# The copy of a tile's gather indices moves from GpSimd to VectorE, in two graph layers

## The chip, the cores and the metric

One core of a Trainium2 chip runs the whole kernel. The metric is device time in microseconds of one execution, as the median of several runs of the same program. Names used below: TensorE is PE in the profile, VectorE is DVE, ScalarE is ACT, GpSimd is POOL, SyncE (which issues plain DMAs) is SP.

## What is computed

Two layers of a graph network on 6250 nodes with 256 features and 106250 edges, sorted by their target `dst`. Each layer adds a graph part, a linear attention ("mix") and a mixture of eight experts to the nodes. Cut to the graph parts:

```python
# layer 0: mean over the neighbours
seg_sum = segment_sum(nodes[senders], receivers, num_segments=6250)
h_neigh = seg_sum / maximum(counts, 1.0)[:, None]
out = concatenate((nodes, h_neigh), axis=1) @ W_left + b_left + nodes @ W_right
# layer 1: softmax attention over the neighbours
scores = h[src] @ a_s + h[tgt] @ a_t
ex = exp(scores - segment_max(scores, tgt)[tgt])
agg = segment_sum(h[src] * (ex / segment_sum(ex, tgt)[tgt])[:, None], tgt)
```

So for every edge one row of a table (the nodes in layer 0, `h` in layer 1) has to be fetched by its index `src`, and rows of the same target have to be added.

## The kernel before

The nodes are cut into 50 tiles of 125, two tiles to a pair, 25 pairs. For each tile a window of 18 x 128 = 2304 consecutive edges is held that contains all its edges: `srcw` (the indices of the rows to fetch, 18 columns per tile) and `relw` (the target within the tile). A tile's gather is 18 indirect DMAs, each of 128 rows, from a table in HBM (`xtab` in layer 0, `htab` in layer 1) into one half of `ring`. Even tiles use half 0, odd tiles half 1. The DMAs read their indices from `idx`, which also has two halves, 128x18 each.

VectorE builds a one-hot of the window (`hot`, 128x2250, from `relw` and `iota`) and TensorE multiplies it with the gathered rows, which adds the rows of each target. In layer 0 that is `segment_sums` (line 1059), and the product needs only `hot` and the rows. In layer 1 VectorE itself reads the gathered rows first: `maxima` (line 2077) takes the score column of the rows into `hk`, multiplies the one-hot with it (line 2086) and reduces it (line 2090). TensorE turns the result (`turn_max`, line 1860), VectorE makes the shift from it (`shift`), TensorE spreads it (`shift_row`), ScalarE makes the exponentials (`edge_exp`, line 1980, into `big`, which lies in `kT_all`), VectorE masks them (`edge_weights`, line 2108), and TensorE forms the sums (`weighted_sums`, line 1871).

Work is software-pipelined by hand: `pipeline` (line 293) calls a `body(j, front, post, ahead)` on each engine for j = 0 to 24. Body j runs the eight experts of pair j, the front of pair j + 1 (its sums, norms, router) in the gaps between experts, and, where `ahead` is set (j = 0 to 22), the one-hots of pair j + 2. Pairs 0 and 1 are prepared ahead of the loop: pair 0 is gathered in the stage before each layer (`gather_x(pool, 0)` and `gather_h(pool, 0)`), pair 1 in the layer's run-in. Every engine runs its own instructions in the order in which they are written, and waits on semaphores.

GpSimd does nothing in the two layers but gather. `gather_x` (line 712) and `gather_h` (line 1537) wait, for tile t, until the sums of tile t - 2 are through (`b_seg`, `c_agg`), copy the tile's indices into `idx`, wait for this copy with `wait_apart` (which issues a one-element add, line 241), and issue the 18 DMAs. VectorE's order in a body of layer 1 is the one in lines 2236 to 2272: `add_input`, `one_hot(j + 2, 0)`, `maxima(j + 2, 0)`, `combine(j + 1)`, expert 0, ..., expert 3, `one_hot(j + 2, 1)`, `maxima(j + 2, 1)`, expert 4, and so on. In layer 0 (lines 1426 to 1455) it is `norm_x2`, `mean(j + 1)`, `one_hot(j + 2, 0)`, expert 0, `extras`, `one_hot(j + 2, 1)`, expert 1.

Many semaphores of layer 0 are used again in layer 1 under new names (`again`); GpSimd clears them at the start of the stage before layer 1 (line 1562).

Of the kernel before, what the change touches and what calls it, by code (L numbers as in the profile page):

```python
# [27 lines left out]
NT = N // T  # L28
PAIRS = NT // 2
TP = 2 * T  # L30
CH = 18
# [43 lines left out]
def gps_kernel(nc, a, out):  # L75
    ctx = ExitStack()
    with ctx:
# [235 lines left out]
        windows = sem("windows_loaded")  # L313
# [392 lines left out]
        dsb = kT_all[:, 0:512].rearrange("p (q d) -> p q d", q=4)  # L706
        gsb = kT_all[:, 512:1536].rearrange("p (q d) -> p q d", q=4)
        b_idx = sem("b_idx")
        b_rows = [sem("b_rows_gathered_0"), sem("b_rows_gathered_1")]
        b_seg = sem("b_segment_sums")  # L710

        def gather_x(pool, i):

            for u in range(2):
                t = i * 2 + u
                wait(pool, b_seg, t - 1)
                wait(pool, b_rows[u], 16 * CH * i)
                pool.tensor_copy(idx[:, u, :], srcw[:, bass.ds(t * CH, CH)]).then_inc(b_idx, 1)
                wait_apart(pool, b_idx, t + 1)
                for c in range(CH):  # L720
                    pool.indirect_dma_start(  # L721
                        ring16[:, u, c, 0:2 * D], None, xtab,
                        bass.IndirectOffsetOnAxis(ap=idx[:, u, c:c + 1], axis=0)).then_inc(b_rows[u], 16)
# [5 lines left out]
        with nc.Block() as block:  # L729
            @block.gpsimd  # L730
            def _(pool):
                wait_apart(pool, windows, 32 * NT)
                gather_x(pool, 0)
                for u in range(2):
                    wait_apart(pool, b_rows[u], 16 * CH)

            @block.vector
            def _(dve):
                dve.memset(dsb, 0.0).then_inc(f_copied, 1)
                dve.wait_ge(f_copied, 1)  # L740
                for h in range(2):
                    r = slice(HD0 * h, HD0 * h + HD0)
                    dve.tensor_scalar(dsb[r, :, r], ps[6][r, :].rearrange("p (q d) -> p q d", q=4)[:, :, r],
                                      1.0 / N, None, ALU.mult).then_inc(f_copied, 1)
                dve.wait_ge(f_product, 1)
                for g in range(2):
                    dve.tensor_copy(gsb[:, 2 * g:2 * g + 2, :].rearrange("p q d -> p (q d)"), ps[g][:, :])\
                        .then_inc(f_copied, 1)
                dve.wait_ge(f_product, 2)
                dve.tensor_tensor(WL[:, 0:KD, :], WL[:, 0:KD, :], ps[2][:, :].rearrange("p (k d) -> p k d", k=KD),  # L750
                                  ALU.add).then_inc(f_copied, 1)
                n = [0]

                def f_step(ins):
                    n[0] += 1
                    ins.then_inc(f_steps, 1)
                    dve.wait_ge(f_steps, n[0])


                dve.wait_ge(windows, 32 * NT)  # L760
                f_step(dve.tensor_copy(relw[:, :], dstw))

                for l in range(2):
                    g_, b_, be_, m_, v_ = (bnc[:, l, v, :] for v in range(5))
                    f_step(dve.tensor_scalar(v_, v_, BN_EPS, None, ALU.add))
                    inverse_root(dve, f_step, bnt[:, l, 0, :], v_, bnt[:, l, 1, :])
                    f_step(dve.tensor_tensor(bn[:, l, 0, :], bnt[:, l, 0, :], g_, ALU.mult))
                    f_step(dve.tensor_tensor(bnt[:, l, 1, :], b_, m_, ALU.subtract))
                    f_step(dve.tensor_tensor(bnt[:, l, 1, :], bnt[:, l, 1, :], bn[:, l, 0, :], ALU.mult))
                    f_step(dve.tensor_tensor(bn[:, l, 1, :], bnt[:, l, 1, :], be_, ALU.add))  # L770

                inverse_root(dve, f_step, hbound[:, :], fl[:, 3:4], fl[:, 2:3])
                f_step(dve.tensor_tensor(hbound[:, :], hbound[:, :], fl[:, 3:4], ALU.mult))
                f_step(dve.tensor_scalar(hbound[:, :], hbound[:, :], 1.51, 1.0, ALU.mult, ALU.add))
                f_step(dve.tensor_scalar(nbound[:, :], hbound[:, :], -1.0, None, ALU.mult))
                rel3 = relw[:, :].rearrange("p (t c) -> p t c", t=NT)
                f_step(dve.tensor_tensor(rel3, rel3, col(thr[:, :], CH), ALU.subtract))
                f_step(dve.tensor_scalar(ge, relw[:, :], 0.0, None, ALU.is_ge))
                f_step(dve.tensor_scalar(lt, relw[:, :], float(T), None, ALU.is_lt))
                f_step(dve.tensor_tensor(ge, ge, lt, ALU.mult))  # L780
                dve.tensor_reduce(fl[:, 0:1], ge, AX, ALU.add).then_inc(f_found, 1)
                dve.wait_ge(s_match, 1)
                f_step(dve.tensor_scalar(fl[:, 1:2], ps[7][:, 0:1], float(E), None, ALU.not_equal))
                f_step(dve.tensor_scalar(fl[:, 2:3], fl[:, 1:2], -1.0, 1.0, ALU.mult, ALU.add))

                f_step(dve.tensor_scalar(relw[:, :], relw[:, :], fl[:, 2:3], fl[:, 1:2], ALU.mult, ALU.subtract))
                f_step(dve.tensor_copy(flag[:, :], fl[0:1, 1:2]))

            @block.tensor
            def _(pe):  # L790
                pe.wait_ge(f_copied, 3)
                for q in range(4):
                    last = pe.matmul(ps[q // 2][:, (q % 2) * D:(q % 2) * D + D], dsb[:, q, :], woutT[:, q, :],
                                     start=True, stop=True)
                last.then_inc(f_product, 1)
                pe.wait_ge(f_copied, 5)
                for k in range(KD):
                    for q in range(4):
                        last = pe.matmul(ps[2][:, k * D:k * D + D], wqkv0[:, q, k * P:k * P + P], gsb[:, q, :],
                                         start=(q == 0), stop=(q == 3))  # L800
                last.then_inc(f_product, 1)
                pe.wait_ge(f_found, 1)
                pe.matmul(ps[7][:, 0:1], ones[:, :], fl[:, 0:1], start=True, stop=True).then_inc(s_match, 1)

            @block.sync
            def _(sp):
                sp.wait_ge(f_product, 2)
                for w, name in ((W1, "L0_ffn_W1"), (W2, "L0_ffn_W2")):
                    sp.dma_start(w[:, :, :, :], a[name].rearrange("e (k p) d -> p e k d", p=P))\
                        .then_inc(load_experts0, 16)  # L810
# [188 lines left out]
        with nc.Block() as block:  # L999
# [294 lines left out]
            def _(dve):  # L1294
                POST_STEPS = NORM_STEPS + ROOT_STEPS

                def one_hot(i, u):
                    t = i * 2 + u
                    wait(dve, b_seg, t - 1)
                    dve.tensor_tensor(hot[:, u, :, :], col(relw[:, bass.ds(t * CH, CH)], T),  # L1300
                                      mid(iota[:, :], CH), ALU.is_equal).then_inc(b_hot, 1)
# [181 lines left out]
        c_xT = again(b_xT)  # L1483
        c_base = again(b_base)
        c_idx = again(b_idx)
        c_rows = [sem("c_rows_gathered_0"), sem("c_rows_gathered_1")]
        c_hot = again(b_hot)
        c_xb = again(b_xb)
# [39 lines left out]
        BALL_STEPS = ROOT_STEPS + 10  # L1528
        TOP_STEPS = 18
        m_max = sem("m_k_max")  # L1530
        m_e = sem("m_k_exp")
        m_t = sem("m_k_turned")
        m_c = sem("m_k_turned_copied")
# [3 lines left out]
        def gather_h(pool, i):  # L1537

            for u in range(2):
                t = i * 2 + u  # L1540
                wait(pool, c_agg, t - 1)
                wait(pool, c_rows[u], 16 * CH * i)
                pool.tensor_copy(idx[:, u, :], srcw[:, bass.ds(t * CH, CH)]).then_inc(c_idx, 1)  # L1543
                wait_apart(pool, c_idx, t + 1)
                for c in range(CH):
                    pool.indirect_dma_start(  # L1546
                        ring[:, u, c, :], None, htab,
                        bass.IndirectOffsetOnAxis(ap=idx[:, u, c:c + 1], axis=0)).then_inc(c_rows[u], 16)

        with nc.Block() as block:  # L1550
# [10 lines left out]
            def _(pool):  # L1561
                for semaphore in reused:
                    pool.sem_clear(semaphore)
                gather_h(pool, 0)
                for u in range(2):
                    wait_apart(pool, c_rows[u], 16 * CH)

            @block.vector
            def _(dve):
                dve.memset(zeros[:, 0:P], 0.0).then_inc(m_copied, 1)  # L1570
                dve.memset(ctxs, 0.0).then_inc(m_copied, 1)
                dve.tensor_reduce(fl[:, 0:1], kT_all[:, :], AX, ALU.max).then_inc(m_max, 1)
# [249 lines left out]
        with nc.Block() as block:  # L1822
# [237 lines left out]
            def _(dve):  # L2060
                def steps(semaphore, before):
# [6 lines left out]
                        dve.wait_ge(semaphore, before + done[0])  # L2068
                    return step

                def one_hot(i, u):
                    t = i * 2 + u
                    wait(dve, c_P, t - 1)
                    dve.tensor_tensor(hot[:, u, :, :], col(relw[:, bass.ds(t * CH, CH)], T),
                                      mid(iota[:, :], CH), ALU.is_equal).then_inc(c_hot, 1)
# [244 lines left out]
```

## Time and profile before

| what | value |
|---|---|
| time, median of 3 runs (lowest, highest) | 3748.0 us (3744.66, 3749.24) |
| profiled execution: span from the first to the last instruction | 3741.3 us |
| TensorE matmul busy in the span | 3201.7 us (86%) |
| VectorE | 2413.8 us (65%) |
| GpSimd | 2120.2 us (57%) |
| ScalarE | 1274.6 us (34%) |
| index copies of GpSimd, layer 0 (line 718) | 50, mean 211 ns |
| index copies of GpSimd, layer 1 (line 1543) | 50, mean 1236 ns |
| gather DMAs on GpSimd, layer 0 / layer 1 | 900, mean 1054 ns / 900, mean 1121 ns |

The span is that of one execution taken with the profiler; the page gives no other time for it, so the median of the runs stands beside it. Busy shares are means over the whole span. The kernel has stages with different limits, so shares of a stage are read from windows, and which wait ends last from the chain of waits and the engines' timelines. In a timeline an entry in square brackets is the time that the engine stood idle before the instruction, and what ended it. A busy TensorE is not a TensorE at its peak, and times on GpSimd are rough.

### The profile page before, as it was taken

How to read it: one execution, taken by the hardware profiler on the slowest of the kernel's cores; microseconds unless marked ns; L12 is line 12 of the kernel's file. 1: busy time of each engine (PE TensorE's matmuls, PEld its weight loads, DVE VectorE, ACT ScalarE, POOL GpSimd, SP SyncE). 2: the span in 40 equal slices, each digit the busy share in tenths (PEclk: the TensorE clock that was granted, in tenths of full speed). 3: DMA queues.
4: the chain of work that ended last, by engine and by line, in shares of the span. 5: the costliest groups of instructions: out<-in, count | busy, mean ns of one | idle time of the engine just before them, and what ended most of it. 6: DMA issues, size and time to landing. Idle time of an engine off the chain costs nothing. (4 is left out here: it accounts for less than half of the span.)

```text
span 3741.3 us, 53255 instructions
## 1 busy us (share of the span) xinstructions
PE 3201.7 (86%) x14540; PEld 2607.9 (70%) x14540; DVE 2413.8 (65%) x6254; ACT 1274.6 (34%) x3021; POOL 2120.2 (57%) x2093
## 2 busy tenths in 40 slices
PE   1888379999999999999997657888888888888888
PEld 1444258888888888888886646777777777777777
DVE  2777446565656565656553456787878787878784
ACT  0455023333333333333332123343333333333332
POOL 0222476666666565656530367777777777676760
PEclk7999689999999999999999578999999898989899
DMA  4222333333333333333320323333333333333330
GB/s 141 69 69 71 110 113 102 109 102 107 106 104 108 103 109 100 110 100 111 99 69 25 110 73 101 85 98 90 97 91 97 90 98 91 97 90 95 90 95 9
DMA packets 221505, 349.71 MB, mean 93 GB/s; under 512 B 61646, under 2 KB 163480, under 8 KB 221461
## 3 DMA queue, kind: packets, MB, share of 16 engines
q0 software_dynamic: 86400, 236.97, 22.4%
q1 hardware_dynamic: 135061, 112.22, 10.1%
q8 instruction: 20, 0.33, 0.0%
q14 instruction: 24, 0.20, 0.0%
HBM read 297.80 MB, written 51.25 MB: 93 GB/s over the span
## 5 line engine op out<-in xcount | busy, mean ns | idle before, releaser
L1546 POOL DMA_INDIRECT ring<-htab,idx x900 | 1009.0, 1121 | 267.6 <-issue 267.1
L721 POOL DMA_INDIRECT ring<-xtab,idx x900 | 948.4, 1054 | 270.7 <-issue 270.2
L1250 ACT ACTIVATE h<-ps,bn 128x250 f32<-128x250 f32 x800 | 401.8, 557 | 933.4 <-PE ps L1055 748.9
L1876 PE MATMUL ps<-ring,kT_all 128*125 128x257 f32 x1800 | 437.8, 405 | 48.4 <-DVE kT_all L2111 48.4
L1876 PEld LDWEIGHTS ps<-ring,kT_all 128*125 128x125 f32 x1800 | 360.5, 202 | 121.0 <-DVE kT_all L2111 58.6
L2025 ACT ACTIVATE h<-ps,cols 128x250 f32<-128x250 f32 x400 | 160.7, 468 | 775.4 <-PE ps L1920 774.8
L1939 PE MATMUL ps<-W,h 128*125 128x256 f32 x1600 | 415.7, 409 | 6.1 <-ACT h L2025 6.1
L1920 PE MATMUL ps<-uT,W 128*128 128x250 f32 x1600 | 397.8, 397 | 0.0
L1055 PE MATMUL ps<-h,W 128*128 128x250 f32 x1600 | 372.6, 375 | 18.4 <-ACT h L1250 18.4
L1183 PE MATMUL ps<-Wo,h 128*125 128x256 f32 x1600 | 380.4, 381 | 3.8 <-ACT h L1250 1.2
L1055 PE MATMUL ps<-uT,W 128*128 128x250 f32 x1600 | 379.1, 379 | 1.8 <-ACT h L1250 1.8
L1920 PEld LDWEIGHTS ps<-uT,W 128*128 128x128 f32 x1600 | 327.6, 206 | 46.0
L1939 PEld LDWEIGHTS ps<-W,h 128*125 128x125 f32 x1600 | 315.0, 203 | 63.0 <-ACT h L2025 15.5
L1055 PEld LDWEIGHTS ps<-h,W 128*128 128x128 f32 x1600 | 301.5, 190 | 58.7 <-issue 25.0
L1183 PEld LDWEIGHTS ps<-Wo,h 128*125 128x125 f32 x1600 | 298.0, 187 | 55.6 <-ACT h L1250 13.9
L1055 PEld LDWEIGHTS ps<-uT,W 128*128 128x128 f32 x1600 | 295.2, 191 | 37.3 <-ACT h L1250 2.5
L1378 DVE SCALAR_TENSOR_TENSOR acc<-ps,wE,acc 125x256 f32<-125x256 f32 x300 | 131.1, 478 | 243.0 <-PE ps L1183 242.4
L1543 POOL COPY idx<-srcw 128x18 int32 (+1 forms) x50 | 61.8, 1236 | 370.9 <-PE ps L1876 221.8
L1985 ACT ACTIVATE kT_all<-ps,ring 128x125 f32<-128x125 f32 x900 | 235.6, 420 | 87.0 <-PE ps L1869 87.0
L1068 PE MATMUL ps<-ring,hot 128*125 128x512 f16 x900 | 209.5, 388 | 48.2 <-DVE hots L1305 34.8
L2090 DVE TENSOR_REDUCE lay<-kT_all 128x125 f32<-128x2250 f32 x50 | 217.0, 4340 | 1.7
L1305 DVE TENSOR_REDUCE hots<-hot 128x125 f16<-128x2250 f16 x50 | 216.3, 4327 | 1.7
(308 smaller groups left out, 4172.7 us busy)
## 6 DMA issues: line engine op xcount, KB each, us to landing
ring<-xtab,idx POOLq DMA_INDIRECT x900, 2.8
ring<-htab,idx POOLq DMA_INDIRECT x900
htab<-hrow SPq DMA_DIRECT2D x25, 252.0 KB
nslow_d<-zeros SPq DMA_DIRECT2D x25, 250.0 KB
xin<-in_x SPq DMA_DIRECT2D x50, 125.0 KB
xtab<-ring SPq DMA_DIRECT2D x50, 125.0 KB
xnT_d<-xT SPq DMA_DIRECT2D x50, 125.0 KB, 3.6
base<-nslow_d SPq DMA_DIRECT2D x25, 250.0 KB
```

What stands on the lines that cost most here:

```text
L721: pool.indirect_dma_start(ring16[:, u, c, 0:2 * D], None, xtab, bass.IndirectOffsetOnAxis(ap=idx[:, u, c:c + 1], axis=0)).then_inc(b_rows[ ...
L1055: last = pe.matmul(ps[bank][:, m * D:m * D + TP], w[:, e, k, m * P:m * P + P], rhs[:, k, :], start=(k == 0), stop=(k == KD - 1))
L1068: pe.matmul(ps[u][0:T, :], hot[:, u, c, :], ring16[:, u, c, 0:2 * D], start=(c == 0), stop=(c == CH - 1))
L1183: last = pe.matmul(ps[4 + e % 2][0:T, u * D:u * D + D], h2[:, k, u * T:u * T + T], Wo[:, e, k, :], start=(k == 0), stop=(k == KD - 1))
L1250: act.activation(target[:, m, :], ps[bank][:, m * D:m * D + TP], ACT.Relu, bias=bn[:, layer, 1, 2 * e + m:2 * e + m + 1], scale=bn[:, laye ...
L1305: dve.tensor_reduce(hots[:, u, :], hot[:, u, :, :].rearrange("p c d -> p d c"), AX, ALU.add)\
L1546: pool.indirect_dma_start(ring[:, u, c, :], None, htab, bass.IndirectOffsetOnAxis(ap=idx[:, u, c:c + 1], axis=0)).then_inc(c_rows[u], 16)
L1876: last = pe.matmul(ps[u][0:T, 0:D + 1], big[:, u, c, :], ring[:, u, c, 0:D + 1], start=(c == 0), stop=(c == CH - 1))
L1920: last = pe.matmul(ps[bank][:, m * D:m * D + TP], W1[:, e, k, m * P:m * P + P], uT[:, k, :], start=(k == 0), stop=(k == KD - 1))
L1939: last = pe.matmul(ps[4 + e % 2][0:T, u * D:u * D + D], src[:, k, u * T:u * T + T], W2[:, e, k, :], start=(k == 0), stop=(k == KD - 1))
L1985: act.activation(big[:, u, c, :], ps[3][:, P:P + T], ACT.Exp, bias=ring[:, u, c, D + 1:D + 2]).then_inc(c_E, 1)
L2090: dve.tensor_reduce(vm[:, u, :], big[:, u, :, :].rearrange("p c d -> p d c"), AX, ALU.max)\
```

## The change

The copy of a tile's indices is taken out of `gather_x` and `gather_h` and issued by VectorE at the head of `one_hot` (new function `keep_indices`), for pairs 1 to 24 in both layers. For pair 0 VectorE copies both tiles' indices in the stage before the layer. GpSimd waits for the copy's semaphore, then issues the DMAs as before. New semaphores (`b_seen`, `c_seen`) count GpSimd's one-element adds, and in the stage before layer 1 VectorE first waits until GpSimd has cleared the reused semaphores (`m_clear`). The wait for the gather two tiles back moves with the copy.

```diff
--- before.py
+++ after.py
@@ -706,6 +706,7 @@
         dsb = kT_all[:, 0:512].rearrange("p (q d) -> p q d", q=4)
         gsb = kT_all[:, 512:1536].rearrange("p (q d) -> p q d", q=4)
         b_idx = sem("b_idx")
+        b_seen = sem("b_idx_seen")
         b_rows = [sem("b_rows_gathered_0"), sem("b_rows_gathered_1")]
         b_seg = sem("b_segment_sums")
 
@@ -714,9 +715,8 @@
             for u in range(2):
                 t = i * 2 + u
                 wait(pool, b_seg, t - 1)
-                wait(pool, b_rows[u], 16 * CH * i)
-                pool.tensor_copy(idx[:, u, :], srcw[:, bass.ds(t * CH, CH)]).then_inc(b_idx, 1)
-                wait_apart(pool, b_idx, t + 1)
+                wait(pool, b_seen, t)
+                wait_apart(pool, b_idx, t + 1).then_inc(b_seen, 1)
                 for c in range(CH):
                     pool.indirect_dma_start(
                         ring16[:, u, c, 0:2 * D], None, xtab,
@@ -736,6 +736,9 @@
 
             @block.vector
             def _(dve):
+                dve.wait_ge(windows, 32 * NT)
+                for u in range(2):
+                    dve.tensor_copy(idx[:, u, :], srcw[:, u * CH:(u + 1) * CH]).then_inc(b_idx, 1)
                 dve.memset(dsb, 0.0).then_inc(f_copied, 1)
                 dve.wait_ge(f_copied, 1)
                 for h in range(2):
@@ -1294,8 +1297,15 @@
             def _(dve):
                 POST_STEPS = NORM_STEPS + ROOT_STEPS
 
+                def keep_indices(i, u):
+                    t = i * 2 + u
+                    wait(dve, b_rows[u], 16 * CH * i)
+                    dve.tensor_copy(idx[:, u, :], srcw[:, bass.ds(t * CH, CH)]).then_inc(b_idx, 1)
+
                 def one_hot(i, u):
                     t = i * 2 + u
+                    if not isinstance(i, int) or i > 0:
+                        keep_indices(i, u)
                     wait(dve, b_seg, t - 1)
                     dve.tensor_tensor(hot[:, u, :, :], col(relw[:, bass.ds(t * CH, CH)], T),
                                       mid(iota[:, :], CH), ALU.is_equal).then_inc(b_hot, 1)
@@ -1483,6 +1493,7 @@
         c_xT = again(b_xT)
         c_base = again(b_base)
         c_idx = again(b_idx)
+        c_seen = again(b_seen)
         c_rows = [sem("c_rows_gathered_0"), sem("c_rows_gathered_1")]
         c_hot = again(b_hot)
         c_xb = again(b_xb)
@@ -1528,6 +1539,7 @@
         BALL_STEPS = ROOT_STEPS + 10
         TOP_STEPS = 18
         m_max = sem("m_k_max")
+        m_clear = sem("m_semaphores_cleared")
         m_e = sem("m_k_exp")
         m_t = sem("m_k_turned")
         m_c = sem("m_k_turned_copied")
@@ -1539,9 +1551,8 @@
             for u in range(2):
                 t = i * 2 + u
                 wait(pool, c_agg, t - 1)
-                wait(pool, c_rows[u], 16 * CH * i)
-                pool.tensor_copy(idx[:, u, :], srcw[:, bass.ds(t * CH, CH)]).then_inc(c_idx, 1)
-                wait_apart(pool, c_idx, t + 1)
+                wait(pool, c_seen, t)
+                wait_apart(pool, c_idx, t + 1).then_inc(c_seen, 1)
                 for c in range(CH):
                     pool.indirect_dma_start(
                         ring[:, u, c, :], None, htab,
@@ -1561,12 +1572,16 @@
             def _(pool):
                 for semaphore in reused:
                     pool.sem_clear(semaphore)
+                carry(pool).then_inc(m_clear, 1)
                 gather_h(pool, 0)
                 for u in range(2):
                     wait_apart(pool, c_rows[u], 16 * CH)
 
             @block.vector
             def _(dve):
+                dve.wait_ge(m_clear, 1)
+                for u in range(2):
+                    dve.tensor_copy(idx[:, u, :], srcw[:, u * CH:(u + 1) * CH]).then_inc(c_idx, 1)
                 dve.memset(zeros[:, 0:P], 0.0).then_inc(m_copied, 1)
                 dve.memset(ctxs, 0.0).then_inc(m_copied, 1)
                 dve.tensor_reduce(fl[:, 0:1], kT_all[:, :], AX, ALU.max).then_inc(m_max, 1)
@@ -2068,8 +2083,15 @@
                         dve.wait_ge(semaphore, before + done[0])
                     return step
 
+                def keep_indices(i, u):
+                    t = i * 2 + u
+                    wait(dve, c_rows[u], 16 * CH * i)
+                    dve.tensor_copy(idx[:, u, :], srcw[:, bass.ds(t * CH, CH)]).then_inc(c_idx, 1)
+
                 def one_hot(i, u):
                     t = i * 2 + u
+                    if not isinstance(i, int) or i > 0:
+                        keep_indices(i, u)
                     wait(dve, c_P, t - 1)
                     dve.tensor_tensor(hot[:, u, :, :], col(relw[:, bass.ds(t * CH, CH)], T),
                                       mid(iota[:, :], CH), ALU.is_equal).then_inc(c_hot, 1)
```

## Rows read from the trace of the kernel before

**Rows 1.** Windows: busy us per engine (instructions), clock, DMA; one pair of layer 0, one of layer 1.

```profile
1120.95:1182.63 61.68, 60.70 (x301) 50.99 (x300) 36.27 (x97) 21.14 (x45) 38.89 (x40) 1.00 0.35 106
2929.25:2990.67 61.42, 53.64 (x232) 44.82 (x232) 48.67 (x114) 23.51 (x65) 43.46 (x41) 0.92 0.35 94
```

**Rows 2.** Chain of waits in layer 1: start us, us, what.

```profile
2959.01 7.83 PE ps L1876 x36
...
2967.10 2.23 POOL idx L1543
...
2971.04 0.95 POOL ring L1546
...
2987.33 0.94 POOL ring L1546
```

**Rows 3.** VectorE's timeline, a body of layer 1 (start us, us, instruction, idle before).

```profile
2931.45 2.50 DVE L2074 TENSOR_TENSOR hot<-relw,iota 128x2250 f16<-128x2250 f32 x1
2936.57 0.24 DVE L2081 TENSOR_SCALAR hk<-ring,hbound 128x18 f32<-128x18 f32 x1 [2.63 <-DMA ring<-htab,idx]
...
2964.09 2.49 DVE L2074 TENSOR_TENSOR hot<-relw,iota 128x2250 f16<-128x2250 f32 x1
2966.50 0.23 DVE L2081 TENSOR_SCALAR hk<-ring,hbound 128x18 f32<-128x18 f32 x1
...
2992.88 2.50 DVE L2074 TENSOR_TENSOR hot<-relw,iota 128x2250 f16<-128x2250 f32 x1
```

**Rows 4.** VectorE's timeline, body 0 of layer 1.

```profile
2240.51 2.50 DVE L2074 TENSOR_TENSOR hot<-relw,iota 128x2250 f16<-128x2250 f32 x1
2255.69 0.23 DVE L2081 TENSOR_SCALAR hk<-ring,hbound 128x18 f32<-128x18 f32 x1 [12.68 <-DMA ring<-htab,idx]
...
2284.26 2.49 DVE L2074 TENSOR_TENSOR hot<-relw,iota 128x2250 f16<-128x2250 f32 x1
```

**Rows 5.** Timeline of VectorE and GpSimd in the stage before layer 0.

```profile
417.69 1.10 DVE L780 TENSOR_TENSOR kT_all<-kT_all 128x900 f32<-128x900 f32 x1
417.79 1.04 POOL L241 TENSOR_TENSOR nothing<-nothing 1x1 f32<-1x1 f32 x1
...
418.98 0.99 POOL L721 DMA_INDIRECT ring<-xtab,idx  x1 [0.15 <-issue]
```

**Rows 6.** DMA issues (page): count, median us from issue to landing.

```profile
ring<-xtab,idx POOLq DMA_INDIRECT x900, 2.8
```

**Rows 7.** TensorE's timeline, body 0 of layer 1.

```profile
2262.89 0.57 PE L1864 MATMUL ps<-ident,lay 128*125 128x128 f32 x1 [13.83 <-DVE lay L2090]
2263.26 3.47 PE L1920 MATMUL ps<-uT,W 128*128 128x250 f32 x8
```

**Rows 8.** VectorE's timeline, run-in of layer 1 (pair 1).

```profile
2173.65 2.49 DVE L2074 TENSOR_TENSOR hot<-relw,iota 128x2250 f16<-128x2250 f32 x1
...
2195.67 0.45 DVE L2081 TENSOR_SCALAR hk<-ring,hbound 128x18 f32<-128x18 f32 x1
...
2204.97 2.49 DVE L2074 TENSOR_TENSOR hot<-relw,iota 128x2250 f16<-128x2250 f32 x1
...
2222.39 0.24 DVE L2081 TENSOR_SCALAR hk<-ring,hbound 128x18 f32<-128x18 f32 x1 [5.23 <-DMA ring<-htab,idx]
```

**Rows 9.** Timeline, start of the stage before layer 1.

```profile
2061.32 0.17 DVE L1570 MEMSET zeros<- 128x128 f32 x1 [7.37 <-PEq L999]
...
2064.42 0.20 POOL L1543 COPY idx<-srcw 128x18 int32<-128x18 int32 x1 [149.12 <-issue]
```

**Rows 10.** Timelines of VectorE and TensorE, a pair of layer 0.

```profile
1134.82 2.49 DVE L1300 TENSOR_TENSOR hot<-relw,iota 128x2250 f16<-128x2250 f32 x1
...
1190.43 4.05 PE L1068 MATMUL ps<-ring,hot 128*125 128x512 f16 x18
```

**Rows 11.** Timelines of VectorE and TensorE, run-in of layer 0 (pair 1).

```profile
487.91 2.50 DVE L1300 TENSOR_TENSOR hot<-relw,iota 128x2250 f16<-128x2250 f32 x1
...
513.57 6.71 PE L1068 MATMUL ps<-ring,hot 128*125 128x512 f16 x18 [9.47 <-DMA ring<-xtab,idx]
```

## Prediction

> **What bounds the kernel now.** I read the stretches first, because the kernel runs two layers of 25 pairs of tiles one after the other and each has its own limit. In layer 0 a pair takes 61.68 us and TensorE is busy for 60.70 of them at a granted clock of 1.00; in layer 1 a pair takes 61.42 us, TensorE is busy for 53.64 and VectorE for 48.67 [rows 1]. So layer 0 is TensorE's, and layer 1 belongs to no single engine: something there is a loop of waits.
>
> The chain of waits shows that loop [rows 2]. The weighted sums of an even tile end, GpSimd copies the indices of the even tile after it (2.23 us), then issues that tile's 18 gather DMAs, one every (2987.33 - 2971.04) / 13 = 1.253 us, and VectorE goes on when the rows have landed. Layer 1 therefore already stands on the gather of the even tile. What matters is how early that gather is released: the copy sits at 2967.10, in the middle of one body, and the rows are wanted in the next.
>
> VectorE's timeline of one body shows where they are wanted [rows 3]. The one-hot of the even tile starts at 2931.45; the next instruction, `hk` in `maxima`, reads the gathered rows and starts at 2936.57 after a wait of 2.63 us for the DMA. The one-hot of the odd tile starts at 2964.09 and its `hk` follows 2.41 us later with no wait. The next body's one-hot starts at 2992.88: 61.43 us per body. Body 0 of layer 1 is the row to keep in mind: there the gather came late, and `hk` waited 12.68 us [rows 4].
>
> **The change, part by part.** It takes one 128x18 copy per tile off GpSimd and puts it on VectorE, at the head of `one_hot`. VectorE executes in program order, so a gather can't begin before VectorE has reached that tile's one-hot. In layer 1 the instruction that needs the gathered rows is the one right behind the one-hot. The whole gather, which ran beside half a body of other work, then stands between two neighbouring instructions of VectorE.
>
> *The copy itself.* No row has it on VectorE. The nearest is `hk`, 128x18 as well, at 0.24 us [rows 3]; I take 0.24. Below it can't be under 0; above, GpSimd's 2.23 for the same copy [rows 2] is the bound, but that copy ran while VectorE held a long instruction, so I stay with 0.24. The rows show GpSimd dearer than VectorE for it. The Trainium skill, GPSIMD Engine Reference, section Key points, says that VectorE is about twice as fast for elementwise work; the rows agree in direction. By that rule alone the kernel would gain; the sum below goes the other way, because the place of the copy outweighs its price.
>
> *From the copy to usable rows.* Right behind the copy VectorE runs the one-hot (2.50 us). A GpSimd instruction that starts under such a two-input VectorE instruction is held until it ends: the one-element add that `wait_apart` issues lasted 1.04 us under a tensor_tensor that ended at 418.79, and the first gather DMA then started at 418.98, 0.19 us after it [rows 5]. This add still stands ahead of the DMAs in the changed kernel. So: 2.50 + 0.19 + 17 x 1.253 (21.3) + 2.8 from the last issue to its landing [rows 6] = 26.8 us, and 27.0 with the copy. If the one-hot did not hold GpSimd, it would be 24.4.
>
> *One body of layer 1 afterwards.* Even tile: 27.0 from the start of its copy to `hk`, instead of 5.1. From there to the odd tile's one-hot I take 28.57 from body 0 [rows 4], where VectorE and TensorE had also waited long, rather than the 27.52 of [rows 3]; the difference of 1.05 is TensorE coming back slowly (the first eight matmuls after its wait of 13.83 us took 3.47 us [rows 7]). Odd tile: 27.0 instead of 2.41. From its `hk` to the next one-hot 2992.88 - 2966.50 = 26.4. Sum 27.0 + 28.6 + 27.0 + 26.4 = 109.0 against 61.4, so 47.6 us more. Nothing else queued can fill these waits: VectorE stands at `hk`, so the adds of the experts behind it stand too; TensorE stands at the transpose of the maxima and then at the PSUM banks that those adds free; ScalarE stands at TensorE. VectorE's own new wait, for the gather two tiles back, costs nothing: the maxima of that tile have used those rows long before. GpSimd's new waits hold back the 18 DMAs behind them and nothing else; that is the wait counted here.
>
> *How many.* Bodies 0 to 22 gather ahead (23 of them). Bodies 1 to 22: 22 x 47.6 = 1047. Body 0 had waited already, 15.18 from one-hot to `hk` [rows 4], so it pays 11.8 + 24.6 = 36.
>
> *Start of layer 1.* Pair 1 is gathered in the run-in: its copy moves from the release by the sums of tile 0 to the one-hot at 2173.65, so `hk` comes at about 2200.7 instead of 2195.67; the odd tile's one-hot moves from 2204.97 to 2210, its `hk` from 2222.39 to 2210 + 27.0 + 1.5 for one more long VectorE instruction that falls into this gather (it can hold GpSimd for 0 to 2.5 us) = 2238.5 [rows 8]. That is 16 us.
>
> *The stage before layer 1.* VectorE must now wait until GpSimd has cleared the reused semaphores. It started at 2061.32, GpSimd was through at 2064.42 [rows 9]; with the add and two copies 3.7 us, on VectorE's path, which that stage follows. In the stage before layer 0 VectorE copies both tiles' indices at once while GpSimd issues the same 36 DMAs in a row: 0.
>
> *Layer 0.* The one-hot isn't followed by a consumer on VectorE: the sums are TensorE's, one body later. From the even tile's one-hot at 1134.82 the copy and two gathers on GpSimd take 0.24 + 2.50 + 0.19 + 17 x 1.253 + 1.25, up to 2.5 more for the second one-hot, 0.35 and 17 x 1.253 + 2.8, some 52.4 us: landing at 1187.2, and the odd tile's sums start at 1190.43 [rows 10]. The cover is 3 us per pair; I cost these at 0. If it were gone, each microsecond over would cost 22 us. Only the first pair pays: pair 1 is now gathered from the one-hot at 487.91 on, after the whole front of pair 0. Even tile landed at 514.9 + 1.5, odd tile at 539.4, and its sums waited for the DMA already, until 513.57 [rows 11]: 26 us.
>
> **Sum:** 1047 + 36 + 16 + 4 + 26 = 1129 us. The profiled execution's span is 3741.3 us, 6.7 below the median of 3748.0, which holds what lies around the span; the difference is added to the median: 4877 us.
>
> **The rivals.**
>
> *The copy leaves the loop (faster).* In the chain the copy costs 2.23 us per pair [rows 2]. If VectorE reached the copy before GpSimd is released, 2.23 - 0.24 would be saved in 23 bodies: 46 us, 3702 us. It decides at VectorE's arrival. Against it: GpSimd is released at 2967.10, VectorE reaches the next even one-hot at 2992.88, 26 us later [rows 2, 3]. The rule on elementwise work in the Trainium skill's GPSIMD Engine Reference (Key points) is the reason one would expect this. 1 in 100.
>
> *Only one of the two waits is paid.* If TensorE had enough queued work to cover the odd tile's wait, a body would be 109.0 - 24.6 = 84.4: 22 x 23 + 12 + 16 + 4 + 26 = 564, 4312 us. For it: TensorE is busy 53.64 us per body [rows 1]. Against: its queue stops at a transpose that needs the maxima, in both halves. 4 in 100.
>
> *TensorE's clock stays down.* With two idle stretches of some 25 us per body it could sit at 1.2 GHz, the lower level, throughout. Its 53.64 us at 0.92 [rows 1] become 98.7 at 0.5; with the 50 us of idle 149 per body, 22 x 87.6 + 82 = 2009, 5757 us. Against: after 13.83 us of idleness the first eight matmuls were slow, and the whole stretch from `hk` to the next one-hot was 1.05 us longer, no more [rows 3, 4, 7]. 3 in 100.
>
> **How the numbers follow.** The forecast has 0.91, the rivals 0.01, 0.04 and 0.03, and 0.01 is left for no change. The range is the forecast's own: if the one-hot holds nothing, 2.4 us per tile fall away, 2 x 2.4 x 23 = 112; if the slow return of TensorE costs up to three times the 1.05 us in each half, that is 5 per body, 115 more. From 4877 this gives 4765 to 4992, rounded to 4760 and 4990; a layer 0 that loses 3 us per pair (66) is inside. A measurement of this kernel can tell about 0.2% from no change. Faster by more 0.01, within 0.01, slower 0.98.
>
> **What would show it.** In the changed profile: a body of layer 1 of some 109 us; `hk` waiting about 24 us for the DMA in both halves; TensorE's waits at the transpose of the maxima near 25 us each; gathers that start right behind the one-hot, with no GpSimd copy; layer 0 still at 61.7 us per pair, with gathers that begin about 10 us later; the second sums of pair 1 near 539 us. Wrong would be: `hk` waiting in one half only, a TensorE waiting for the gather in layer 0, or matmuls at half speed through whole bodies.

## The result, and the profile after

The changed kernel takes 4859.4 us (median of 4 runs, 4859.2 to 4861.8), the kernel before 3746.3 in the same comparison: a ratio of 1.297, with a 95% interval of 1.296 to 1.299. The forecast was 4877. The profiled execution's span is 4857.6 us, 1116.3 more than before.

Windows of the changed kernel first (one pair of layer 0, then two bodies of layer 1; columns as in [rows 1]):

```profile
1162.74:1224.42 61.68, 60.70 (x302) 51.00 (x301) 36.44 (x100) 21.13 (x45) 39.09 (x38) 1.00 0.36 106
3619.55:3726.96 107.41, 54.10 (x232) 45.40 (x232) 48.62 (x115) 23.51 (x63) 38.80 (x38) 0.74 0.20 54
3726.96:3835.68 108.72, 53.80 (x232) 45.17 (x232) 48.64 (x115) 23.51 (x63) 38.80 (x38) 0.74 0.20 53
```

Against [rows 1] the pair of layer 0 is the same to 0.01 us. The bodies of layer 1 have the same work (TensorE 54 us, VectorE 48.6) in 107.4 and 108.7 us instead of 61.4: all that came is idle time. No engine is busy for longer by more than 0.5 us; GpSimd even has less (38.8 for 43.5), as its DMA issues average 0.95 us instead of 1.12. In the kernel before, some of them fall beside a two-input VectorE instruction of 2.50 us and last up to 2.86 us.

VectorE's timeline of a body, from the even tile's `hk` over the odd tile to the next body's copy:

```profile
3619.55 0.23 DVE L2103 TENSOR_SCALAR hk<-ring,hbound 128x18 f32<-128x18 f32 x1 [24.23 <-DMA ring<-htab,idx]
...
3648.51 0.16 DVE L2089 COPY idx<-srcw 128x18 int32 x1
3648.59 2.49 DVE L2096 TENSOR_TENSOR hot<-relw,iota 128x2250 f16<-128x2250 f32 x1
3675.37 0.23 DVE L2103 TENSOR_SCALAR hk<-ring,hbound 128x18 f32<-128x18 f32 x1 [24.29 <-DMA ring<-htab,idx]
...
3700.16 0.17 DVE L2089 COPY idx<-srcw 128x18 int32 x1
```

GpSimd's timeline of the gather between that copy and that `hk`:

```profile
3648.76 2.37 POOL L241 TENSOR_TENSOR nothing<-nothing 1x1 f32<-1x1 f32 x1 [31.03 <-DVE idx L2089]
3651.28 0.96 POOL L1557 DMA_INDIRECT ring<-htab,idx  x1
3652.55 0.95 POOL L1557 DMA_INDIRECT ring<-htab,idx  x1 [0.31 <-issue]
...
3672.54 0.95 POOL L1557 DMA_INDIRECT ring<-htab,idx  x1 [0.30 <-issue]
```

These two fences read together are the whole case. The copy ends, GpSimd's add is released and lies under the one-hot until 3651.13 (2.37 us for one element); the first DMA issues 0.20 us after the one-hot's end; the 18th issues 17 x 1.251 = 21.3 us later; the rows are usable 2.83 us after that. VectorE, which had finished its one-hot at 3651.08, waits 24.29 us. In the kernel before, the odd tile's gather ran beside the first half of the body (first DMA at 2939.82, last at 2963.14) and the even tile's beside the second half (from 2969.74 on), and the waits were 0 and 2.63 [rows 3].

The waits of the changed kernel over the span (engine, line, waited for: us in total, times, longest):

```profile
...
POOL nothing L241 <- DVE idx L2089: 1424.3, 48, 65.0
PE ps L1879 <- DVE lay L2112: 1239.8, 50, 26.7
...
DVE hk L2103 <- DMA ring<-htab,idx: 1138.2, 48, 24.4
```

The same two waits of TensorE and VectorE in the kernel before:

```profile
PE ps L1864 <- DVE lay L2090: 176.3, 50, 13.8
...
DVE hk L2081 <- DMA ring<-htab,idx: 79.2, 24, 12.7
```

`hk` now waits 1138.2 us in 48 places; before it was 79.2 in 24. TensorE's wait for the maxima grew with it, from 176.3 to 1239.8. These are not two losses: it is one wait, seen on two engines. GpSimd's first row is the same circle from the other side: it sits idle because VectorE reaches the copy late.

The chain of waits in layer 1 shows the circle in order (it answers to [rows 2]; start us, us, what):

```profile
3648.76 2.37 POOL nothing L241
3651.28 0.96 POOL ring L1557
...
3672.54 2.81 DMA ring<-htab,idx
3675.64 2.51 DVE kT_all L2108
3678.17 4.34 DVE lay L2112
3682.64 0.57 PE ps L1879
```

In [rows 2] the gather was released by TensorE's sums half a body earlier. Now VectorE's one-hot releases it, and its landing releases VectorE.

The run-in and body 0 of layer 1, VectorE (answers to [rows 8] and [rows 4]):

```profile
2207.42 2.50 DVE L2096 TENSOR_TENSOR hot<-relw,iota 128x2250 f16<-128x2250 f32 x1
2234.46 0.24 DVE L2103 TENSOR_SCALAR hk<-ring,hbound 128x18 f32<-128x18 f32 x1 [5.57 <-DMA ring<-htab,idx]
2243.54 0.17 DVE L2089 COPY idx<-srcw 128x18 int32<-128x18 int32 x1
...
2272.21 0.24 DVE L2103 TENSOR_SCALAR hk<-ring,hbound 128x18 f32<-128x18 f32 x1 [16.48 <-DMA ring<-htab,idx]
2290.82 0.17 DVE L2089 COPY idx<-srcw 128x18 int32<-128x18 int32 x1
...
2317.68 0.23 DVE L2103 TENSOR_SCALAR hk<-ring,hbound 128x18 f32<-128x18 f32 x1 [24.28 <-DMA ring<-htab,idx]
```

And the two small places: TensorE in the run-in of layer 0 (answers to [rows 11]), then the start of the stage before layer 1 (answers to [rows 9]):

```profile
518.78 7.07 PE L1071 MATMUL ps<-ring,hot 128*125 128x512 f16 x18 [25.31 <-DMA ring<-xtab,idx]
541.32 4.10 PE L1071 MATMUL ps<-ring,hot 128*125 128x512 f16 x9 [11.97 <-DMA ring<-xtab,idx]
...
2094.96 0.18 POOL L241 TENSOR_TENSOR nothing<-nothing 1x1 f32<-1x1 f32 x1 [142.12 <-issue]
2095.17 0.25 DVE L1584 COPY idx<-srcw 128x18 int32<-128x18 int32 x2 [10.75 <-POOL nothing L241]
```

The second sums of pair 1 start at 541.32 instead of 513.57; VectorE's wait at the start of the stage is 10.75 instead of 7.37.

### The profile page after: what moved, and what is told of

It is laid out like the page before. It is cut to its first block, busy times and chain, and to the rows that moved or that the text cites. A ratio compares the mean times of both kernels' runs of the same rounds, so it can differ in the third digit from the quotient of the medians.

```text
span 4857.6 us, 53295 instructions
## 1 busy us (share of the span) xinstructions
PE 3224.8 (66%) x14540; PEld 2630.2 (54%) x14540; DVE 2418.0 (50%) x6354; ACT 1274.7 (26%) x3021; POOL 2000.7 (41%) x1994
## 4 chain that ended last, share of the span: by engine, by line
POOL 18%; DVE 12%; issue 9%; PE 7%; ACT 6%; DMA 3%; DVEq 0%; POOLq 0%; ACTq 0%
POOL ring L1557 15%; ACT kT_all L2000 5%; DVE lay L2112 4%; PE ps L1935 3%; DMA ring<-htab,idx 3%; DVE kT_all L2108 3%; POOL nothing L241 2%; PE ps L1954 2%; ACT L2021 1%; PE ps L1879 1%; DVE acc L2255 1%; PE ps L1891 1%; ACT L2000 0%; ACT h L2040 0%; DVE v_all L2255 0%
## 5 line engine op out<-in xcount | busy, mean ns | idle before, releaser
L721 POOL DMA_INDIRECT ring<-xtab,idx x900 | 899.8, 1000 | 266.7 <-issue 260.9
L1557 POOL DMA_INDIRECT ring<-htab,idx x900 | 854.0, 949 | 266.4 <-issue 261.0
L241 POOL TENSOR_TENSOR nothing<-nothing 1x1 f32<-1x1 f32 x106 | 177.1, 1671 | 1900.2 <-DVE idx L2089 1424.3
L1879 PE MATMUL ps<-ident,lay 128*125 128x128 f32 x50 | 28.6, 572 | 1239.8 <-DVE lay L2112 1239.8
L1879 PEld LDWEIGHTS ps<-ident,lay 128*125 128x125 f32 x50 | 14.2, 284 | 1252.8 <-issue 1153.0
L2103 DVE TENSOR_SCALAR hk<-ring,hbound 128x18 f32<-128x18 f32 x50 | 11.8, 235 | 1138.2 <-DMA ring<-htab,idx 1138.2
L1935 PE MATMUL ps<-uT,W 128*128 128x250 f32 x1600 | 418.4, 412 | 0.0
L1058 PE MATMUL ps<-uT,W 128*128 128x250 f32 x1600 | 379.1, 379 | 1.8 <-ACT h L1253 1.8
L1935 PEld LDWEIGHTS ps<-uT,W 128*128 128x128 f32 x1600 | 341.4, 215 | 49.8
L1058 PEld LDWEIGHTS ps<-uT,W 128*128 128x128 f32 x1600 | 295.2, 191 | 37.3 <-ACT h L1253 2.5
```

What stands on the lines that cost most here:

```text
L241: return engine.tensor_tensor(target, nothing[0:1, 0:1], nothing[0:1, 1:2], ALU.add)
L721: pool.indirect_dma_start(ring16[:, u, c, 0:2 * D], None, xtab, bass.IndirectOffsetOnAxis(ap=idx[:, u, c:c + 1], axis=0)).then_inc(b_rows[ ...
L1058: last = pe.matmul(ps[bank][:, m * D:m * D + TP], w[:, e, k, m * P:m * P + P], rhs[:, k, :], start=(k == 0), stop=(k == KD - 1))
L1557: pool.indirect_dma_start(ring[:, u, c, :], None, htab, bass.IndirectOffsetOnAxis(ap=idx[:, u, c:c + 1], axis=0)).then_inc(c_rows[u], 16)
L1935: last = pe.matmul(ps[bank][:, m * D:m * D + TP], W1[:, e, k, m * P:m * P + P], uT[:, k, :], start=(k == 0), stop=(k == KD - 1))
```

## The experiments

All times are medians beside runs of the kernel before on the same chip (3744.2 us beside e1, e2, e3 and e6, 3744.3 beside the others). "Early" below means that VectorE copies the indices well ahead of GpSimd's release.

| run | us | ratio to before, 95% interval |
|---|---|---|
| e1_layer0: change in layer 0 alone | 3775.1 | 1.0085 (1.007, 1.010) |
| e2_layer1: change in layer 1 alone | 4832.2 | 1.290 (1.288, 1.292) |
| e3_early: layer 1, all copies on VectorE, early | 3773.0 | 1.006 (1.004, 1.009) |
| e9_weights: as e3, at another early place | 3752.2 | 1.0005 (0.998, 1.003) |
| e4_even_late: layer 1, only even copies late | 4252.6 | 1.135 (1.131, 1.139) |
| e5_odd_late: layer 1, only odd copies late | 4253.2 | 1.135 (1.131, 1.139) |
| e7_nine: changed kernel, 9 DMAs per gather in layer 1 (half of the rows are left out) | 4310.9 | 1.150 (1.146, 1.154) |
| e6_behind: changed kernel, copy behind the one-hot | 4879.2 | 1.303 (1.301, 1.305) |

### One layer at a time

The edit takes the change back in one of the layers; in layer 1, for the first run:

```diff
-                wait(pool, c_seen, t)
-                wait_apart(pool, c_idx, t + 1).then_inc(c_seen, 1)
+                wait(pool, c_rows[u], 16 * CH * i)
+                pool.tensor_copy(idx[:, u, :], srcw[:, bass.ds(t * CH, CH)]).then_inc(c_idx, 1)
+                wait_apart(pool, c_idx, t + 1)
...
                 def one_hot(i, u):
                     t = i * 2 + u
-                    if not isinstance(i, int) or i > 0:
-                        keep_indices(i, u)
```

> The change in layer 0 alone; layer 1 as before. My theory (what costs is that VectorE itself reads the gathered rows right behind the one-hot, and only layer 1 does that): the pairs of layer 0 stay at 61.7 us, only the first gather ahead of the loop is late, so the time is that of before plus about 26 us, 3765 to 3785. Rival (each copy on VectorE, with its semaphores, has a price of its own, the same in both layers): half of the 1113 us, about 4300.

> The change in layer 1 alone; layer 0 as before. My theory: everything but the 26 us of the first pair of layer 0 is here, so about 4830 us (4820 to 4840), bodies of layer 1 at 108.4 us. Rival (a price per copy in both layers): about 4300.

Measured: +30.9 and +1088.0 us, together 1118.9 against 1113.1 for both. So the same copy, with the same semaphores, costs nothing per pair in layer 0 and 47 us per pair in layer 1. A pair of layer 0 with the change alone:

```profile
1903.66:1965.34 61.68, 60.70 (x302) 51.03 (x301) 36.45 (x99) 21.10 (x45) 37.79 (x38) 1.00 0.35 106
```

A price per copy is ruled out.

### All copies on VectorE, but early

```diff
                         maxima(j + 2, 0)
+                        keep_indices(j + 3, 0)
...
                         maxima(j + 2, 1)
+                        keep_indices(j + 3, 1)
```

with the call in `one_hot` gone, the pairs 1 and 2 copied in the run-in in the same way, and `srcw` widened by two tiles' zeroed columns, which the last bodies copy and nobody gathers.

> Layer 0 as before. In layer 1 VectorE still copies the indices of every tile, with the same semaphores, but one body earlier (right behind the maxima of the pair before), so that the copy is done when GpSimd is released by the sums. My theory (the place of the copy costs, not the copy): the 1113 us are gone, the time is within 15 us of before or up to 40 us under it, as 2.23 us of GpSimd per pair leave the loop, but the one-element add is held by VectorE where the copy was held; hk waits at most some 3 us for the even tile and nothing for the odd. Rival (VectorE's copies, or the handshake between VectorE and GpSimd, cost by themselves): stays near 4830.

Measured: 3773.0 us. 1088 became 29: the place of the copy is what costs. But 29 us over before lies outside the range that I gave (15 over at most). Two things are in the trace. First, the saving of 2.23 us per pair isn't there. VectorE and GpSimd where the sums of an even tile release the gather:

```profile
2976.30 2.50 DVE L2097 TENSOR_TENSOR kT_all<-hot,hk 128x2250 f32<-128x2250 f16 x1
2976.63 2.23 POOL L241 TENSOR_TENSOR nothing<-nothing 1x1 f32<-1x1 f32 x1 [6.66 <-PE ps L1882]
2979.00 0.96 POOL L1548 DMA_INDIRECT ring<-htab,idx  x1
```

The copy is gone from GpSimd, and the one-element add in its place lasts the same 2.23 us, to the end of VectorE's two-input instruction. From the release to the first DMA it is 2.37 us, against 2.66 in the kernel before (2967.08 to 2969.74): 0.3 us saved. The 2.23 us in [rows 2] was the hold, not the copy.

Second, five of six executions took 3772 to 3776 us, one 3747. In the profiled one layer 1 starts 3.0 us late (the first `hk` at 2137.22 instead of 2134.27), as VectorE waits for the cleared semaphores. The other 26 us come in the loop. After six bodies between 60.2 and 62.7 us it runs, from 2628 to the end, at about 62.4 and 63.85 us by turns, with `hk` of the even tile waiting 3.9 us. Two successive bodies:

```profile
2944.81:3007.17 62.36, 51.92 (x226) 43.62 (x225) 48.64 (x116) 23.49 (x63) 43.12 (x37) 0.89 0.34 93
3007.17:3071.02 63.85, 55.31 (x242) 46.56 (x241) 48.87 (x116) 23.50 (x63) 44.79 (x39) 0.92 0.34 91
```

That gave a second question: is the 29 us a price of the copy after all? The next run moved each copy on, behind `edge_weights`, which comes 12 to 16 us later:

```diff
                         maxima(j + 2, 0)
-                        keep_indices(j + 3, 0)
...
                         edge_weights(j + 2, 0)
+                        keep_indices(j + 3, 0)
```

> As the run with all copies of layer 1 early, but each copy lies half a body later, right behind edge_weights of the tile before in the same half, still ahead of GpSimd's release by that tile's sums. That other run was mostly 29 us over before (five executions of 3772 to 3776 us, one of 3747): its bodies fell into a rhythm of 62.5 and 63.85 us by turns. Theory: that is a second rhythm of the same loop and no price of the copy, so executions here lie near 3746 or near 3773 again, whichever rhythm they fall into, and none far outside. Rival (the copy's 0.2 us right behind maxima delays VectorE's next work in the loop): all executions at 3746 or below.

Measured: six executions from 3742.9 to 3753.3, the median 3752.2, no difference that can be told from before. Neither expectation holds as put: the times lie between the two values. Its trace shows why. `hk` of the even tile in four bodies of one execution:

```profile
2881.10 0.24 DVE L2092 TENSOR_SCALAR hk<-ring,hbound 128x18 f32<-128x18 f32 x1 [3.92 <-DMA ring<-htab,idx]
...
2944.91 0.23 DVE L2092 TENSOR_SCALAR hk<-ring,hbound 128x18 f32<-128x18 f32 x1 [3.85 <-DMA ring<-htab,idx]
...
3192.28 0.23 DVE L2092 TENSOR_SCALAR hk<-ring,hbound 128x18 f32<-128x18 f32 x1 [2.70 <-DMA ring<-htab,idx]
...
3253.69 0.24 DVE L2092 TENSOR_SCALAR hk<-ring,hbound 128x18 f32<-128x18 f32 x1 [2.65 <-DMA ring<-htab,idx]
```

The first two are 63.81 us apart, the last two 61.41: one execution with the same instructions in every body has both rhythms, and leaves the slow one half way. The kernel before has bodies of it too, at the start of layer 1 (62.35 and 64.29 us, with waits of 3.93 and 4.00 at 2318.04 and 2382.33), and then settles to 61.4. Of the eleven executions of the kernel before beside this run, without any copy on VectorE, two took 3759.6 and 3765.6 us; whether they stayed longer in the slow rhythm, no trace shows. So the slow rhythm isn't a price of the copy: it stands where there is no such copy, and it goes where there is one. What keeps the run with the copies behind `maxima` in it, five times in six, stays open.

### One late copy per body

```diff
                 def one_hot(i, u):
                     t = i * 2 + u
+                    if u == 0 and (not isinstance(i, int) or i > 0):
+                        keep_indices(i, u)
...
                         maxima(j + 2, 0)
-                        keep_indices(j + 3, 0)
```

against the early run, with a semaphore of its own for each half; `u == 1` and the odd calls in the other run.

> Layer 0 as before. In layer 1 only the even tiles' indices are copied ahead of their one-hot, as in the change; the odd tiles' are copied early, as in the run with all copies early. My theory (each late copy costs the length of one gather between two neighbouring instructions of VectorE, and the two add up): hk of the even tile waits 24 us in every body, hk of the odd tile under 3; 22 x 23 + 12 + 5 + 4 = 527, about 4270 us (4240 to 4300). Rival (only one of the two waits is paid: TensorE's queued work covers the other, so either alone costs nearly as much as both): 4700 or more here or in the run with odd tiles alone, or next to nothing here.

> Layer 0 as before. In layer 1 only the odd tiles' indices are copied ahead of their one-hot, the even tiles' early. My theory: hk of the odd tile waits 24 us in every body, 22 x 24.6 + 25 + 11 + 4 = 581, about 4325 us (4290 to 4340); with the run with even tiles alone the two increases together make 1087 give or take 40. Rival (only one of the two waits is paid): the two increases together are far from 1087, either near 540 or near 2000.

Measured: +508 and +509. VectorE with the even copies late, then (second fence) with the odd ones late:

```profile
3227.30 2.49 DVE L2088 TENSOR_TENSOR hot<-relw,iota 128x2250 f16<-128x2250 f32 x1
3229.70 0.23 DVE L2095 TENSOR_SCALAR hk<-ring,hbound 128x18 f32<-128x18 f32 x1
...
3281.35 0.24 DVE L2095 TENSOR_SCALAR hk<-ring,hbound 128x18 f32<-128x18 f32 x1 [24.28 <-DMA ring<-htab,idx]
```

```profile
3262.00 0.23 DVE L2095 TENSOR_SCALAR hk<-ring,hbound 128x18 f32<-128x18 f32 x1
...
3317.45 0.23 DVE L2095 TENSOR_SCALAR hk<-ring,hbound 128x18 f32<-128x18 f32 x1 [24.25 <-DMA ring<-htab,idx]
...
3344.82 0.23 DVE L2095 TENSOR_SCALAR hk<-ring,hbound 128x18 f32<-128x18 f32 x1
```

Each wait stands in its own half, and a body lasts 83.6 or 83.1 us: either late copy alone costs 21 to 22 us, the second one on top of it 25 (108.4 less 83.6 or 83.1). That only one wait is paid is ruled out. The run with odd copies late lies under what I expected (4290 to 4340), and its trace shows the term I left out: with the odd half 24 us longer, the even gather has landed in time, and its old wait of 2.65 us is gone in most bodies (0 at 3262.00 and 3344.82). 22 such waits would be 58 us, most of the 72 by which the expected sum was too high. The two increases make 1017 and not 1087 for the same reason: the old wait of 2.65 us is gone in each of these two runs, so that adding them takes it off twice, while in the kernel with both copies late it is gone once.

### Half the DMAs

```diff
-                for c in range(CH):
+                for c in range(CH if isinstance(i, int) else H):
...
```

`H` is half of `CH`, so 9; the counts that VectorE waits for follow it.

> The changed kernel, but in layer 1 the gathers of pairs 1 to 24 have 9 DMAs instead of 18: half of the edges' rows are not fetched and the slots keep the rows of pair 0. My theory (the wait is the length of the gather): each of the two waits of a body becomes 9 x 1.253 = 11.3 us shorter, 22.6 per body and some 22 in the run-in: 4859 - 23 x 22.6 - 22 = about 4320 us (4280 to 4350), hk waits 13 us. Rival (the wait is a fixed price of the handshake between VectorE and GpSimd, or of the rows' landing): 4850.

Measured: 4310.9 us, 548.6 under the changed kernel. Two successive `hk`:

```profile
3100.69 0.23 DVE L2105 TENSOR_SCALAR hk<-ring,hbound 128x18 f32<-128x18 f32 x1 [13.07 <-DMA ring<-htab,idx]
...
3141.38 0.24 DVE L2105 TENSOR_SCALAR hk<-ring,hbound 128x18 f32<-128x18 f32 x1 [12.99 <-DMA ring<-htab,idx]
```

24.25 less 13.0 is 11.25 us for nine DMAs, 1.25 each: the wait is the issue of the gather, DMA by DMA. A fixed price of the handshake is ruled out.

### The copy behind the one-hot

```diff
-                    if not isinstance(i, int) or i > 0:
-                        keep_indices(i, u)
                     wait(dve, c_P, t - 1)
                     dve.tensor_tensor(hot[:, u, :, :], col(relw[:, bass.ds(t * CH, CH)], T),
                                       mid(iota[:, :], CH), ALU.is_equal).then_inc(c_hot, 1)
+                    if not isinstance(i, int) or i > 0:
+                        keep_indices(i, u)
```

> The changed kernel, but with the copy of a tile's indices right behind the tile's one-hot instruction instead of ahead of it, in both layers. My theory (the one-hot holds GpSimd's add to its end, so the gather begins only behind the one-hot in any case): the same time as the changed kernel within 25 us, 4850 to 4885. Rival (the gather begins under the one-hot): each tile of layer 1 loses a further 2.4 us, 2 x 2.4 x 23 = 110, about 4970.

Measured: 4879.2, 20 more than the changed kernel and not 110. The timelines of VectorE and GpSimd at one gather:

```profile
3708.83 2.50 DVE L2094 TENSOR_TENSOR hot<-relw,iota 128x2250 f16<-128x2250 f32 x1
3711.24 0.17 DVE L2089 COPY idx<-srcw 128x18 int32 x1
...
3711.50 0.18 POOL L241 TENSOR_TENSOR nothing<-nothing 1x1 f32<-1x1 f32 x1 [29.71 <-DVE idx L2089]
3711.83 0.96 POOL L1557 DMA_INDIRECT ring<-htab,idx  x1
```

With nothing to hold it the add takes 0.18 us, and the first DMA follows the one-hot's end by 0.50 us instead of 0.20. Putting the copy ahead of the one-hot bought 0.3 us per tile, not 2.5.

## Why the prediction came out, step by step

| step | forecast, us | measured, us |
|---|---|---|
| bodies 1 to 22 of layer 1 | 1047 | 1028 |
| body 0 | 36 | 37.2 |
| run-in of layer 1 | 16 | 15.9 |
| stage before layer 1 | 4 | 4.0 |
| first pair of layer 0 | 26 | 25.4 |
| start of the program; tail of layer 0; end | 0 | 2.3; 2.7; 0.6 |
| sum | 1129 | 1116.3 |

The measured terms are differences of times between the two traces; that of bodies 1 to 22, for one, is 2399.13 to 4758.11 after (from the copy to the last `hk`) less 2311.62 to 3642.41 before (from the one-hot to the last `hk`).

*The gather as a wait between two neighbouring instructions* is shown from three sides: it goes with the place (early copies), with the number of DMAs (half of them), and stands in each half by itself. From copy to `hk` it measured 26.86 us for the forecast's 27.0: the copy starts only 0.08 us ahead of the one-hot, where I had put 0.24; the rest of that term, 0.19, 21.3 and 2.8, came as 0.20, 21.3 and 2.8.

*The length of a body* was forecast at 109.0 against 61.4, +47.6; it measured 108.4 against 61.7 on the average, +46.7. The term of bodies 1 to 22 is 19 too high: 0.6 us in the body afterwards, and 0.3 in the body before, which I had read from the steady bodies, while the first ones are 62 to 64 us long.

*TensorE's slow return* was bounded at three times 1.05 us per half, and that upper end wasn't needed: `hk` to the next copy took 28.96 and 24.79 us in the first of the bodies shown, 29.84 and 25.30 in the next, 54 to 55 in all as in the forecast. But that sum came out by two misses that offset each other: the first stretch is 0.4 to 1.2 us longer than the 28.6 put down for it, the second 1.1 to 1.6 shorter than the 26.4. The granted clock, with a mean of 0.74 in these bodies (0.92 before), fits this. TensorE's first eight matmuls behind the even tile's wait, in the changed kernel and, in the second fence, before:

```profile
3627.19 3.54 PE L1935 MATMUL ps<-uT,W 128*128 128x250 f32 x8
```

```profile
2944.05 1.88 PE L1920 MATMUL ps<-uT,W 128*128 128x250 f32 x8
```

In the changed kernel they take nearly twice as long, after a wait of 25.08 us instead of 3.40, and the stretch from this `hk` to the next copy or one-hot lasts 28.96 us (clock 0.80) instead of 27.52 (clock 1.00). Behind the odd tile's wait the first sixteen take 3.17 and 1.85 us, where before they took 3.62 and 3.02, and the stretch lasts 24.79 us (0.78) instead of 26.38 (0.82). Read this way, the lower clock cost 1.4 us in the first half of this body and 2.3 in the next one's; the second half came out shorter by 1.6 and 1.1, so that little is left over a body, and TensorE's busy time stayed at 54 us.

*The hold of GpSimd under the one-hot* is shown by the add, 2.37 us ahead and 0.18 behind. The Trainium skill, SBUF — State Buffer, section Who interferes with whom, says that a VectorE instruction with two SBUF inputs contends with a GpSimd instruction that reads SBUF, over a shared port pair that it calls an exclusive lock, and that the order of issue decides who waits. This case's add agrees, at 0.18 us alone and 2.37 under the one-hot, which had started 0.17 us ahead of it.

*Layer 0* came as forecast: nothing per pair, and the first gather late. The tail of layer 0 wasn't foreseen: with the change in layer 0 alone it is 2.5 us longer too, and the matmuls of one group there took 3.78 us instead of 1.99 while the granted clock of that stretch was 0.79 instead of 0.87.

*Where a step was wrong:* "The rows show GpSimd dearer than VectorE for it", and with it the price of the first rival, 46 us. The early run met that rival's condition, VectorE there before GpSimd's release, and saved 0.3 us between release and first DMA, not 2.0. I had written that the 2.23 us were taken under a long VectorE instruction, and then priced the rival as if they were the copy's own. Unheld, the copy takes 0.20 us on GpSimd [rows 9] and 0.16 to 0.17 on VectorE. The Trainium skill's GPSIMD Engine Reference, section Engine selection, limits the factor of about two to two-input operations and puts one-input ones near line rate. 0.20 against 0.17 agrees with that, as far as a copy of 18 columns can tell, and the factor of two that I quoted from Key points is no price for this copy.

## What to carry to other kernels

Before moving a step to another engine, look up when that engine reaches the new place, and what its next instruction needs: a copy of 0.2 us cost 47 us per pair because the transfer that it releases is consumed two instructions later in the same queue. The same move with the copy 35 to 37 us ahead of that place costs nothing that can be told. And a duration on GpSimd beside a two-input VectorE instruction can be mostly that instruction's remaining time (2.23 us here for a copy of 0.20); take the price of an operation from a row where nothing holds it.

## What the runs showed that was not expected

The loop of layer 1 has two rhythms with the same instructions: 61.4 us per body, with the even `hk` waiting 2.65 us, and a mean of 63.1, with 3.9. The profiled execution before the change starts in the slow one and leaves it after a few bodies. The two with early copies leave it too, but fall back into it at about 2628; the one with copies behind `edge_weights` leaves it at about 3008, the one with copies behind `maxima` stays to the end. There it makes the 26 us in the loop, nearly as much as the whole change costs in layer 0; a small gain or loss in such a loop should not be read from one execution.
